# Expert rows of a mixture layer turned by SBUF-to-SBUF DMA transposes in place of TensorE transposes

### Which function is being tuned?

```python
def _moe(x, gate_w, w_up, w_down, expert_bias):      # DIM 1024, 8 experts, top 2, HIDDEN 2048
    xf = x.reshape(-1, dim)
    scores = jax.nn.sigmoid(xf @ gate_w.T)
    _, sel = jax.lax.top_k(scores + expert_bias, TOP_K)
    top_scores = jnp.take_along_axis(scores, sel, axis=-1)
    def body(acc, ew):
        e, wu, wd = ew
        w_t = jnp.sum(jnp.where(sel == e, top_scores, 0.0), axis=-1)
        xe = xf * w_t[:, None]
        h = jnp.square(jax.nn.relu(xe @ wu.T))
        return (acc + h @ wd.T, None)
    out, _ = jax.lax.scan(body, jnp.zeros_like(xf), (jnp.arange(NUM_EXPERTS), w_up, w_down))
    return out

x = _layernorm(x + _L0_attn_ref(x, ...))             # three projections, a scan over time, norm, out projection
x = _layernorm(x + _moe(x, ...))
```

### What does the change do?

The eight TensorE transposes of a block and the copy from PSUM are gone. SyncE issues, for each of the 40 blocks in order, one transposing DMA from `XG` to `XTT`, as soon as the block's rows have landed and the up products of the group two back have read the buffer. The up product of a unit waits for the DMAs of its own blocks. The gather into a ring slot waits for the transposing DMA that reads it, where it waited for TensorE. The load of `x1` for the last stage waits for the last ten transposing DMAs.

```diff
@@ -232,9 +232,13 @@
         sem = {s: st.enter_context(nc.semaphore(s)) for s in LOADS}
         wsem = [st.enter_context(nc.semaphore(f"w{i}")) for i in range(NSLOT)]
         gsem = [st.enter_context(nc.semaphore(f"rows{s}")) for s in range(RING)]
+        xtsem = [st.enter_context(nc.semaphore(f"xt{s}")) for s in range(2 * GBLK)]
         ysem = [st.enter_context(nc.semaphore(f"y{i}")) for i in range(YRING)]
         tsem = [st.enter_context(nc.semaphore(f"ya{i}")) for i in range(NSUB)]
         xrsem = [sem["d_xr0"], sem["d_xr1"], sem["d_xr2"], sem["d_xr3"]]
+
+        def turned(blk):
+            return xtsem[blk % (2 * GBLK)], 16 * (blk // (2 * GBLK) + 1)
 
         def up(name, *event):
             return sg[name].up(*event)
@@ -440,16 +444,6 @@
             T_.matmul(P[0][:, 64:64 + NBLK], TOK[:, :], ONEHOT[:, :], start=True, stop=True
                       ).then_inc(*up("p_count", 2))
 
-            def rows_t(blk):
-                eng.wait_ge(gsem[blk % RING], 16 * (blk // RING + 1))
-                if blk >= GBLK:
-                    eng.wait_ge(*at("a_xt", blk - 1))
-                bank = 3 + blk if blk < GBLK else 3
-                for k in range(KC):
-                    ins = T_.transpose(PB[bank][:, k * 128:(k + 1) * 128],
-                                       XG[:, blk % RING, k * 128:(k + 1) * 128], IDB)
-                ins.then_inc(*up("p_xt", blk))
-
             def weights(n, quarter):
                 s = OFGROUP[n] % 2
                 eng.wait_ge(wsem[4 * s + quarter], 16 * (TURN[n] + 2 - s))
@@ -459,9 +453,8 @@
                 cols, g = 128 * WIDTH[n], OFGROUP[n]
                 off = 128 * (FIRST[n] - GBLK * g)
                 each = 4 // WIDTH[n]
-                eng.wait_ge(*at("a_xt", FIRST[n + 1] - 1 if n > 0 else 2))
-                if n == 0:
-                    eng.wait_ge(*at("v_xt", 3))
+                for b in range(WIDTH[n]):
+                    eng.wait_ge(*turned(FIRST[n] + b))
                 for piece in range(PIECES[n]):
                     q = PFIRST[n] + piece
                     if q >= 3:
@@ -490,16 +483,12 @@
                                         w[:, k, :], start=(k == 0), stop=(k == HC - 1))
                     ins.then_inc(*up("p_dn", blk, half))
 
-            eng.wait_ge(*at("v_tab", "idx"))
-            for blk in range(GBLK):
-                rows_t(blk)
+            eng.wait_ge(*at("v_tab", "sidx"))
             for n in range(NLIST + 1):
                 if n < NLIST:
                     up_unit(n)
                 if n > 0:
                     for b in range(WIDTH[n - 1]):
-                        if FIRST[n - 1] + b + GBLK < NBLK:
-                            rows_t(FIRST[n - 1] + b + GBLK)
                         down_block(n - 1, b)
 
 
@@ -1015,10 +1004,6 @@
                     eng.wait_ge(ysem[blk % YRING], 16 * (blk // YRING))
                 V.tensor_copy(YB[blk % YRING], U[2 + blk % 2][:, :]).then_inc(*up("v_yb", blk))
 
-            for blk in (1, 3):
-                eng.wait_ge(*at("p_xt", blk))
-                V.tensor_copy(XTT[0][:, :, blk * 128:(blk + 1) * 128],
-                              PB[3 + blk].rearrange("p (k t) -> p k t", k=KC)).then_inc(*up("v_xt", blk))
             for n in range(NLIST + 1):
                 if n < NLIST:
                     squares(n)
@@ -1207,25 +1192,9 @@
                     eng.wait_ge(*at("v_h", q - 2))
                 S.activation(RE[q % 2], P[q % 3], AF.Relu).then_inc(*up("a_relu", q))
 
-            def rows_t(blk):
-                g = blk // GBLK
-                eng.wait_ge(*at("p_xt", blk))
-                if g >= 2:
-                    eng.wait_ge(*at("p_up", PFIRST[MEMBERS[g - 2][-1] + 1] - 1))
-                S.activation(XTT[g % 2][:, :, (blk % GBLK) * 128:(blk % GBLK + 1) * 128],
-                             PB[3 + blk if blk < GBLK else 3].rearrange("p (k t) -> p k t", k=KC), AF.Copy
-                             ).then_inc(*up("a_xt", blk))
-
-            for blk in (0, 2, 4):
-                rows_t(blk)
-            for n in range(NLIST + 1):
-                if n < NLIST:
-                    for q in range(PFIRST[n], PFIRST[n + 1]):
-                        relu(q)
-                if n > 0:
-                    for b in range(WIDTH[n - 1]):
-                        if FIRST[n - 1] + b + GBLK < NBLK:
-                            rows_t(FIRST[n - 1] + b + GBLK)
+            for n in range(NLIST):
+                for q in range(PFIRST[n], PFIRST[n + 1]):
+                    relu(q)
 
             def col(k, i, n=1):
                 return LASTS[:, k * NSUB + i:k * NSUB + i + n]
@@ -1306,7 +1275,7 @@
                     for b in range(WIDTH[n]):
                         blk = FIRST[n] + b
                         if blk >= RING:
-                            eng.wait_ge(*at("p_xt", blk - RING))
+                            eng.wait_ge(*turned(blk - RING))
                         col = PLACE[n] + b
                         G.indirect_dma_start(XG[:, blk % RING, :], None, x1_d,
                                              bass.IndirectOffsetOnAxis(IDX[:, col:col + 1], 0)
@@ -1463,7 +1432,15 @@
                     SY.dma_start(x1_d[r:r + 128, :], X1B[:, j, :]
                                  ).then_inc(sem["d_x1"], 16)
             x1_n = x1_d.rearrange("(n p) c -> p n c", p=128)
-            eng.wait_ge(*at("p_xt", NBLK - 1))
+            for blk in range(NBLK):
+                g, off = blk // GBLK, 128 * (blk % GBLK)
+                eng.wait_ge(gsem[blk % RING], 16 * (blk // RING + 1))
+                if g >= 2:
+                    eng.wait_ge(*at("p_up", PFIRST[MEMBERS[g - 2][-1] + 1] - 1))
+                SY.dma_start_transpose(XTT[g % 2][:, :, off:off + 128], XG[:, blk % RING, :]
+                                       ).then_inc(xtsem[blk % (2 * GBLK)], 16)
+            for blk in range(NBLK - 2 * GBLK, NBLK):
+                eng.wait_ge(*turned(blk))
             eng.wait_ge(*at("p_up", PFIRST[MEMBERS[NGRP - 2][-1] + 1] - 1))
             SY.dma_start(X1L[:, 0:13, :], x1_n[:, 0:13, :]).then_inc(sem["d_x1in"], 16)
             eng.wait_ge(*at("p_up", PFIRST[NLIST] - 1))
```

More of the change, by code:

```diff
@@ L94 @@
 SIGNALS = ("p_k", "p_v", "p_r", "p_stat", "p_wo", "p_xg", "p_fold", "p_rank", "p_count", "p_tok",
-           "p_up", "p_dn", "p_xt",
+           "p_up", "p_dn",
            "a_dec", "a_k", "a_t", "a_osq", "a_sums", "a_cvec", "a_sq", "a_root", "a_x1b", "a_score",
-           "a_relu", "a_xt", "a_ss", "a_sd", "a_out",
+           "a_relu", "a_ss", "a_sd", "a_out",
            "v_mix", "v_kv", "v_scan", "v_state", "v_wkv", "v_o", "v_fold", "v_xg",
            "v_wo", "v_st", "v_z", "v_ln", "v_lg", "v_mask", "v_pre", "v_dst", "v_tab", "v_fin", "v_h", "v_yb",
-           "v_xt", "v_hot", "v_z1", "v_z2", "v_nm", "v_set", "v_omt", "v_rq", "v_tok",
+           "v_hot", "v_z1", "v_z2", "v_nm", "v_set", "v_omt", "v_rq", "v_tok",
            "g_hot", "g_x")
```

### What does the profiler show before the change?

How to read it: one execution, slowest core, us unless ns; L and a number is a source line. 1 busy time by engine, 2 the same in 40 slices (tenths; PEclk the granted TensorE clock), 3 DMA queues, 4 the chain that set the end, 5 groups by cost and what they waited for, 6 DMA issues and landing times.

```text
span 1136.1 us, 16740 instructions; the slowest of 8 cores (1100.1 to 1136.1 us)
## 1 busy us (share of the span) xinstructions
PE 939.6 (83%) x5934; PEld 538.9 (47%) x6009; DVE 476.6 (42%) x999; ACT 337.5 (30%) x524; POOL 286.1 (25%) x295
## 2 busy tenths in 40 slices
PE   3799789799699642999899999997899899999500
PEld 1363354364354321454454644665566566676200
DVE  4584786877978644112112112121122122221295
ACT  4341262363362230322212213122122122121066
POOL 2000032035236526224131231321321322211400
PEclk9889778979889885999899999998899899999855
DMA  8992205005002096799997594995757757131275
GB/s 174 192 239 79 75 1 186 1 1 186 1 27 86 10 177 129 158 158 159 203 163 179 89 162 139 157 203 107 178 100 133 166 103 140 39 122 47 108 298 205
DMA packets 32897, 144.19 MB, mean 127 GB/s; under 512 B 11181, under 2 KB 11309, under 8 KB 27824
## 3 DMA queue, kind: packets, MB, share of 16 engines
q0 software_dynamic: 22384, 102.93, 46.5%
q1 hardware_dynamic: 10432, 40.19, 10.2%
HBM read 415.84 MB, written 23.07 MB: 386 GB/s over the span
## 4 chain that ended last, share of the span: by engine, by line
PE 63%; DVE 16%; issue 9%; DMA 8%; ACT 2%; POOL 1%; DVEq 1%; ACTq 0%; SPq 0%; POOLq 0%
PE U L474 24%; PE U L489 23%; PE U L254 6%; PE U L409 4%; DMA W<-wx,WIDX 4%; DVE W L530 3%; PE U L268 3%; DMA W<-wv 2%; DVE W L1042 2%; DVE W L538 2%; PE U L449 1%; DVE W L525 1%; PE U L290 1%; DMA F<-xt 1%; DVE W L583 1%
## 5 line engine op out<-in xcount | busy, mean ns | idle before, releaser
L474 PE MATMUL U<-F,W 128*128 128x128 bf16 (+2 forms) x2551 | 295.0, 278 | 22.8 <-DMA W<-wx,WIDX 11.3
L489 PE MATMUL U<-W,F 128*128 128x512 bf16 x1241 | 278.4, 380 | 2.4 <-issue 0.4
L474 PEld LDWEIGHTS U<-F,W 128*128 128x128 bf16 x2560 | 215.3, 100 | 104.0 <-issue 29.0
L254 PE MATMUL U<-F,W 128*128 128x512 bf16 x877 | 207.4, 397 | 32.4 <-DMA W<-wk 18.3
L1208 ACT ACTIVATE F<-U 128x512 bf16<-128x512 f32 x160 | 95.5, 597 | 343.3 <-PE U L474 315.9
L489 PEld LDWEIGHTS U<-W,F 128*128 128x128 bf16 x1280 | 124.2, 98 | 143.2 <-issue 1.5
L1009 DVE TENSOR_TENSOR F<-F 128x512 bf16<-128x512 bf16 x160 | 68.2, 426 | 249.6 <-ACT F L1208 235.2
L254 PEld LDWEIGHTS U<-F,W 128*128 128x128 bf16 x896 | 90.2, 102 | 146.3 <-issue 53.7
L1016 DVE CAST F<-U 128x1024 bf16<-128x1024 f32 x40 | 49.0, 1225 | 247.2 <-PE U L489 241.0
L1300 POOL DMA_INDIRECT W<-wx,WIDX x80 | 80.7, 1009 | 270.0 <-PE U L474 182.0
L1324 POOL DMA_INDIRECT z<-F,SIDX x40 | 41.2, 1031 | 183.6 <-DVE F L1016 176.4
(11 more groups left out here) (193 smaller groups left out, 646.8 us busy)
## 6 DMA issues: line engine op xcount, KB each, us to landing
F<-xt SPq DMA_DIRECT2D x4, 2052.0 KB, 13.6
W<-xr SPq DMA_DIRECT2D x16, 512.0 KB, 8.8
W<-wx POOLq DMA_DIRECT2D x4, 2048.0 KB
W<-z POOLq DMA_DIRECT2D x16, 512.0 KB, 10.8
out<-W SPq DMA_DIRECT2D x16, 512.0 KB, 2.8
W<-wo SPq DMA_DIRECT2D x1, 4096.0 KB, 26.1
x<-W SPq DMA_DIRECT2D x16, 256.0 KB, 9.9
F<-x SPq DMA_DIRECT2D x1, 3328.0 KB, 11.6
```

Source lines behind the costliest of these rows:

```text
L254: ins = T_.matmul(P[bank], w[:, kc, col * 128:(col + 1) * 128], x[:, kc, :], start=(kc == 0), stop=(kc == KC - 1))
L474: ins = T_.matmul(P[q % 3][:, i * cols:(i + 1) * cols], w[:, k, (hb % 8) * 128:(hb % 8 + 1) * 128], XTT[g % 2][:, k, off:off + cols], star ...
L489: ins = T_.matmul(P[4 + 2 * (blk % 2) + half], HT[:, k, off:off + 128], w[:, k, :], start=(k == 0), stop=(k == HC - 1))
```

### How long did it take before?

| | us |
|---|---|
| time, median of 3 (lowest, highest) | 1136.32 (1135.37, 1174.44) |
| profiled execution, its own time | 1137.67 |
| span of its slowest core, core 0 | 1136.1 |
| spans of the eight cores | 1100.1 to 1136.1 |
| TensorE busy, core 0 | 939.6 (83%) |
| VectorE / ScalarE / GpSimd busy | 476.6 / 337.5 / 286.1 |
| software DMA queue (weights, gathers, scatters) | 102.93 MB, 46.5% of 16 engines' span |
| hardware DMA queue (SyncE) | 40.19 MB, 10.2% |

### What was expected?

The prediction took TensorE to bound the kernel (97% busy from 475 to 550 us). From 1136 us it took 22 for the transposes, added 3 at the start and 6 of weight waits: 1123 us, range 1107 to 1200 us.

### Faster or slower?

Run time went up by 18.0%.

The changed kernel took 1338.23 us (median of 4 executions, 1329.26 to 1361.4), against 1135.84 us for the kernel before in the same executions. The ratio is 1.180 (95% interval 1.167 to 1.192): 18% slower. On the slowest core of each, the expert stage, from its first gather to the end of its last product, now takes 825.3 us (432.9 to 1258.2 us) where it took 623.2 us (442.3 to 1065.6 us); the last stage takes some 70 us in both. So the loss lies in the expert stage. The cores now differ widely among themselves, in every execution: 1177.2 to 1327.4 us in the profiled one, whose own time is 1329.26 us, against 1100.1 to 1136.1 us before. The slowest core, 5, is shown.

The account below looks back on a forecast made before the run.

Parts of the forecast that it names:

- TensorE's 22 us leave the path: Between up and down products, removed transposes keep TensorE busy 0.64 us a block; 35 blocks outside the first group give 22 us.
- A block's 256 KB hold the engines for 1.5 us, and the weights come 6 us later in all: DMA engines in full stretches: at 173 GB/s 1.5 us a block, 60 us for all; waits for weights add 6 us.
- The latency is hidden, 14 us for each of five serial DMAs: Steady state: rows are gathered two groups ahead, a group lasts about 70 us, so five serial DMAs have some 14 us each.
- The start costs 0 to 6 us more, say 3: First gather to first up product: the fourth block's transposing DMA must land first, adding 0 to 6 us, say 3.
- The strongest way to end slower: Small pieces make transposing DMAs hold queues 6 us a block, 240 us in all; 1240 us at worst, over-2%-slower chance 0.32.
- the 113 us of slack: DMA engines over the whole kernel: a slack of about 0.2 of 565 us, set against 240 us of transposing DMA time.
- milder figure of 1190 us: The end time given for the strongest way to end slower if half of the weight waits are hidden.

### Why was the prediction wrong?

The prediction was 1123 us, 1% faster, with 1107 to 1200 us as range; the kernel took 1338.23 us, 18% slower. **The main cause: several transposing DMAs queued at once beside the weight loads jam the 16 DMA engines, and TensorE then waits for weights.** On the slowest core TensorE waited 172.5 us for weights in the expert stage, where it had waited about 11 us. Four runs carry it. With plain copies of the same bytes in the same 256-byte pieces under the same waits, which leave the rows unturned, the kernel took 1162.26 us. With the transposing DMAs kept and most of the weight loads of the expert stage left out it took 1133.92 us, against 1122.45 us for the kernel before without them. With the transposing DMAs issued one at a time it took 1188.98 us, and with two at a time 1304.86 us.

Point by point:

- *TensorE's 22 us leave the path.* The mechanism was right, the size was not kept. The 320 transposes went, but TensorE's busy time fell only from 939.6 to 937.0 us on the slowest cores. Its up and down products grew from 573.4 us (295.0 + 278.4) to 591.8 us (302.2 + 289.6), by 18.4 us: the granted clock is lower where TensorE waited (0.72 from 850 to 950 us, between its levels of 1.2 and 2.4 GHz, with TensorE 41% busy; 1.00 from 650 to 750 us, where it was busy throughout; 0.842 over the whole span, where the slowest core had 0.890). So the lower clock reads as a consequence of the waits. With plain copies, which have few of them, the busy time fell by 12.4 us, to 927.2 us.

- *A block's 256 KB hold the engines for 1.5 us, and the weights come 6 us later in all.* This is the step that failed. Worked from the 173 GB/s of a full stretch, 1.5 us is what a transposing DMA takes when little else runs (1.5 us with few weight loads; a plain copy beside all of them 1.3 us). Beside weight loads the 40 DMAs held the engines for 249 us (27.5% of 1327.4 us, less 115.9 us of other work on the queue), 6.2 us each, and they held them while hardly moving anything: in the bad stretches the engines were 1.2 busy at 90 GB/s, where 0.69 to 0.96 had moved 141 to 173 GB/s. A rate in bytes could not show that. In place of 6 us, the waits for weights rose by 161 us (172.5 against 11.3 us). The Trainium skill, "Advanced Engine Details and Errata", section "X-Bar Transpose (TRN2)", has transposing DMAs as fast as regular ones; with few weight loads beside them the trace agrees within a fifth (1.5 against 1.3 us), with many it does not (6.2 us).

- *The latency is hidden, 14 us for each of five serial DMAs.* Also wrong. The rows of the third group landed at 553 us in the changed kernel, and the fourth transposing DMA, the last that the group's first up product needs, at 630 us; with plain copies it was 564 and 637 us. TensorE waited 18.7 us there, and 18.0 us with plain copies. The sum treated the DMAs as a stream with its own rate. But their packets of 256 bytes take turns with weight packets of 16,384 bytes that hold an engine for 1.2 to 1.6 us: with plain copies an engine started 31 small packets beside 23 weight packets from 585 to 620 us, and 345 small ones in the ten us from 630 us on, when no weight packet was left. A block has 66 packets per engine (42,240 more packets on the queue, over 40 blocks and 16 engines), so I estimate some 80 us a block while the software queue is full (66 times 1.2 us). Four blocks got through in 77 and 73 us only because that queue ran empty for a while.

- *The start costs 0 to 6 us more, say 3.* Too small: from the first gather to the first up product the changed kernel took 28.9 to 35.9 us on its eight cores, the kernel before 10.7 to 14.3 us, some 20 us more. With plain copies it was 31.6 against 14.3 us on the same core, so this cost is not one of turning.

- *The strongest way to end slower: a transposing DMA moves small pieces and holds the engines 6 us a block, 240 us in all, at worst 1240 us.* Its price was very close on the slowest core (6.2 us, 249 us), but that is luck: it blamed the small pieces, and the same pieces copied plainly held the engines for 1.3 us, while on core 4 of the same profiled execution a transposing DMA held them for 2.3 us. Its account of the loss was not close: it let the 113 us of slack in the DMA engines absorb nearly half. But the jam comes where weights are wanted, and the slack lies elsewhere, so TensorE's waits rose by about 205 us (240.3 us in the expert stage against some 35), nearly all of it time. Its milder figure of 1190 us, for half of the waits hidden, is also added up wrongly: half of 127 us of waits less the 22 us saved gives 1178 us.

What is shown and what is only argued. Shown: turning, not copying, brings the jam (a plain copy also keeps its bytes in their partition, so turning and crossing partitions are one thing here); it needs the weight loads beside it; one DMA at a time nearly avoids it and two do not; it is sporadic, since with the last twenty blocks copied plainly one core stood still from 550 to 750 us and another had no such stretch. Argued: the inner mechanism. In the records groups of packets begin and end together: 9 transposing packets of 4.9 us each, while four weight packets ran one after the other at 1.2 us each, and 11 weight packets of 11.4 us each beside seven such. On the slowest core 1,475 transposing packets took over 1 us, four in five of them a whole number of weight packets long; with plain copies none did, with one DMA at a time 111. It looks as if the engines that serve one transposing DMA wait for the one that lags behind with its weight packets, and a second transposing DMA lets them drift further apart. No run separates this from other forms of mutual waiting, and no run allowed three or four at a time. One and two in flight were each seen in one execution of eight cores; the slowest core of the one (1187.4 us) lies below seven of the eight cores of the other.

The account closes roughly: plain copies 26 us over the kernel before (the waits at the start and for the third group, less what TensorE saves), and the turning mode 176 us on top, of which one at a time gives back 149 us. None of the forms with all weight loads was faster than the kernel before.

### What carries over to other kernels?

Taking 22 us of work off a busy TensorE is worth nothing if it goes to a resource that the path leans on next: read how the DMA engines' share and rate go together in the stage, and count packets ahead of yours, not bytes. A transposing DMA is cheap where no other queue is full; beside large loads let only one be in flight (which here still left the kernel 53 us slower than TensorE's transposes), issue it long before its data is wanted, and judge it on the slowest of all cores over several executions. A DMA share that rises while the GB/s fall is the sign to look for.

### What did the runs show of the hardware?

- A 256-byte packet of a transposing DMA held its engine for 24 ns in one stretch and for 458 ns on average in the next 70 us of the same core.
- Two transposing DMAs of one queue in flight beside weight loads gave 1304.86 us, one in flight 1188.98 us. The Trainium skill, "DMA: Bandwidth & Descriptors", section "Rules for kernel authors", says that a transpose next to ordinary DMAs needs nothing. For the time that did not hold in these runs.
- A small DMA on the hardware queue gets its turn packet by packet: beside weight packets of 16,384 bytes an engine started 31 small packets and 23 large ones in 35 us, so that 256 KB SBUF-to-SBUF copies, 1.3 us of the engines' time each, crept for tens of us.
- Of the transposing packets on the slowest core, 3.6% took over 1 us and held 71% of their time, mostly for whole multiples of the 1.226 us of a weight packet; plain copies of the same size had none over 0.21 us.
